# Context attention: value projections moved between steps, and sums of probabilities over four key tiles joined on GpSimd

## The edit

Sums are made by TensorE only in the steps of odd j and the last of a quad; before an odd one GpSimd adds the `added` of the step before to that of its own. The value projections move from steps 3, 9, 10, 16, 17, 23, 24 to 1, 8, 10, 15, 17, 22, 24; the two transposes of the context and the output projection each come one step later.

```diff
+    def summed(self, j):
+        return self.own or j % 2 == 1 or j == len(self.pairs) - 1
+    def joined(self, j):
+        return not self.own and j % 2 == 1
...
-            put(15, 1, "ctx", j=0)
+            put(16, 1, "ctx", j=0)
             put(19, 2, "x_turned")
-            put(22, 1, "ctx", j=1)
-        for j, i in enumerate((3, 9, 10, 16, 17, 23, 24)):
+            put(23, 1, "ctx", j=1)
+        for j, i in enumerate((1, 8, 10, 15, 17, 22, 24)):
             prepare(i, 1, True, "v", j=j)
...
-        proj_at = (2, 2)
+        proj_at = (3, 2)
...
-        if pv:
+        if pv and s.summed(steps[k][1]):
             plan.append(Ev("sums", s=s, g=steps[k][0], j=steps[k][1], i=zero + k))
...
         if e.kind == "mix":
             e.free = summed.get(e.i - ADDS32)
+            e.adds = adds
             if s.pairs[e.j][1] - s.pairs[e.j][0] == 2:
-                added[e.i] = len(added) + 1
+                adds += 1 + s.joined(e.j)
+                added[e.i] = adds
...
         if e.kind == "sums":
-            summed[e.i] = len(summed) + 1
+            sums += 1
+            summed[e.i] = sums
+            if s.joined(e.j):
+                summed[e.i - 1] = sums
             e.added = added.get(e.i)
...
                     if e.free:
                         pool.wait_ge(S["sums"], e.free)
+                    if not own and e.adds:
+                        pool.wait_ge(S["added"], e.adds)
                     pool.tensor_tensor(added[:, e.i % ADDS32, :, :], probs[:, b, :, 0, :], probs[:, b, :, 1, :],
                                        ALU.add).then_inc(S["added"], 1)
+                    if s.joined(e.j):
+                        pool.wait_ge(S["added"], e.adds + 1)
+                        pool.tensor_tensor(added[:, e.i % ADDS32, :, :], added[:, e.i % ADDS32, :, :],
+                                           added[:, (e.i - 1) % ADDS32, :, :], ALU.add).then_inc(S["added"], 1)
```

More of the change, by code:

```diff
@@ L966, in schedule32 @@
     plan = [e for cur in range(-2, BATCH + 1) for e in segment32(s, cur)]
-    n = u = casts = takes = 0
+    n = u = casts = takes = adds = sums = 0
     used, uses = [0, 0, 0], [0, 0, 0]
```

## The program it belongs to

```python
def _mha(x, y, ..., causal):                  # here x: 256 x 128, y: context, 1601 x 64
    xn = _ln(x, lnx_g, lnx_b)
    yn = _ln(y, lny_g, lny_b)
    q = jnp.einsum('bsc,hcd->bhsd', xn, wq)   # H = 16 heads, D = 32
    k = jnp.einsum('btc,hcd->bhtd', yn, wk)
    v = jnp.einsum('btc,hcd->bhtd', yn, wv)
    a = jax.nn.softmax(jnp.einsum('bhsd,bhtd->bhst', q, k) * D ** (-0.5), axis=-1)
    o = jnp.einsum('bhst,bhtd->bhsd', a, v)
    ...
```

## The kernel as it stood

| | |
|---|---|
| time, median of 3 runs | 7793.97 us (7776.19 to 7797.02) |
| profiled execution: its own time | 7805.02 us |
| profiled execution: span | 7803.3 us |
| busy over the span | PE 89%, DVE 76%, ACT 64%, POOL 30% |
| context attention of layer 2 | additions on GpSimd run from 4027.6 to 5950.7 us |
| TensorE busy in 4300 to 5500 us | 1113.43 us of 1200 |
| VectorE, ScalarE, GpSimd busy there | 862.88, 732.03 and 669.15 us |
| granted TensorE clock there | 1.00 |

### One profiled run, no edit

The page is one execution under the profiler, slowest core; times in us unless marked ns, Lnnn a source line. Parts: engine busy times, 40 slices in busy tenths (PEclk is TensorE's granted clock), DMA queues, the critical chain, the costliest instruction groups (busy, mean ns, idle before and its releaser), DMA issues. The chain is left out here.

```text
span 7803.3 us, 186325 instructions
## 1 busy us (share of the span) xinstructions
PE 6932.4 (89%) x73814; PEld 3133.2 (40%) x73814; DVE 5893.4 (76%) x12885; ACT 4967.2 (64%) x9846; POOL 2320.7 (30%) x2368
## 2 busy tenths in 40 slices
PE   6999999977999998788769999999997789999979
PEld 2333333353333333344424444444444433333335
DVE  6888888856989987677657777777775379989955
ACT  4777888734888885444335656656654158888842
POOL 1222222111122120244435555555555112122100
PEclk9999999987999999788879999999999689999989
DMA  4444443104443431000100000000001153443400
GB/s 99 90 99 95 92 89 85 42 28 97 87 96 75 102 89 25 28 15 17 37 24 10 6 10 9 7 10 7 6 3 45 31 109 84 86 97 74 98 23 14
DMA packets 319830, 417.82 MB, mean 54 GB/s; under 512 B 56533, under 2 KB 238054, under 8 KB 318969
## 3 DMA queue, kind: packets, MB, share of 16 engines
q1 hardware_dynamic: 317432, 405.36, 23.0%
q10 hardware_dynamic: 1536, 0.53, 0.0%
HBM read 225.41 MB, written 174.66 MB: 51 GB/s over the span
## 5 line engine op out<-in xcount | busy, mean ns | idle before, releaser
L688 ACT ACTIVATE a_probs<-scores_ps 128x512 f32<-128x512 f32 (+2 forms) x5248 | 2821.3, 591 | 358.5 <-PE scores_ps L608 266.4
L747 DVE TENSOR_REDUCE a_unit_max<-bank 128x1 f32<-128x512 f32 x3072 | 2003.5, 683 | 180.0 <-PE bank L595 145.5
L625 PE MATMUL bank<-a_probs,a_v_sb 128*9 128x256 f32 (+1 forms) x20992 | 1615.9, 380 | 29.3 <-ACT a_out_sb L695 20.3
L1294 ACT ACTIVATE cross_probs<-scores_ps 128x512 f32<-128x512 f32 (+1 forms) x1792 | 869.5, 571 | 602.2 <-PE scores_ps L1189 601.7
L608 PE MATMUL scores_ps<-a_stack 64*128 64x256 bf16 (+1 forms) x10496 | 1131.5, 275 | 63.1 <-ACT a_probs L688 55.8
L747 DVE TENSOR_REDUCE a_unit_max<-scores_ps 128x1 f32<-128x512 f32 x1536 | 1049.8, 683 | 162.4 <-PE scores_ps L595 145.2
L1376 DVE TENSOR_REDUCE cross_unit_max<-bank 128x1 f32<-128x512 f32 x1536 | 981.7, 685 | 245.8 <-PE bank L1175 242.6
L595 PE MATMUL bank<-a_stack 63*128 63x512 bf16 (+2 forms) x3413 | 1039.2, 372 | 5.8 <-DVE a_unit_max L747 1.3
L1460 POOL TENSOR_TENSOR cross_added<-cross_probs 128x1024 f32<-128x1024 f32 x384 | 905.8, 2359 | 395.9 <-PE bank L1222 330.7
L608 PEld LDWEIGHTS scores_ps<-a_stack 64*128 64x128 bf16 (+1 forms) x10496 | 373.1, 96 | 994.8 <-ACT a_probs L688 833.8
L512 POOL CAST a_parts<-a_qk 128x512 bf16<-128x512 f32 (+3 forms) x225 | 118.0, 525 | 1893.7 <-ACT a_qk L707 1814.1
(11 more groups left out here) (421 smaller groups left out, 9975.2 us busy)
## 6 DMA issues: line engine op xcount, KB each, us to landing
a_stack_dram<-a_parts SPq DMA_DIRECT2D x288, 400.2 KB, 4.3
a_stack<-a_stack_dram SPq DMA_DIRECT2D x256, 348.2 KB, 8.1
a_stack<-a_stack_dram SPq DMA_DIRECT2D x128, 444.2 KB, 9.8
a_ctxT<-in_ctxT SPq DMA_DIRECT2D x48, 400.2 KB, 5.0
a_stack_dram<-a_parts SPq DMA_DIRECT2D x288, 64.0 KB, 2.6
a_stack_dram<-a_parts SPq DMA_DIRECT2D x96, 128.0 KB, 2.7
f_x<-x_after_dram SPq DMA_DIRECT2D x32, 256.0 KB, 3.3
x_after_dram<-a_res SPq DMA_DIRECT2D x48, 128.0 KB, 4.6
```

Source lines behind the costliest of these rows:

```text
L625: ins = pe.matmul(out_bank[32 * h:32 * h + V8, q0:TOK], v[0:n, e.t, 4 * e.g + h, :], A.probs[0:n, held, o + q0:o + TOK], start=(e.t == 0), ...
L688: act.activation(by_pair(A.probs[0:n, b, a * 512:(a + 1) * 512])[:, :, q0:TOK], by_pair(score_bank[(2 * e.i + a) % 3][0:n, :])[:, :, q0:TO ...
L747: ins = dve.tensor_reduce(unit_max[:, e.g % 2, qt, 2 * a + j, c:c + 1], bank[:, 0:e.s.chunks[c][1]], AX.X, ALU.max)
L1294: act.activation(probs[0:n, b, h, 0:m, :].rearrange("p m q -> p (m q)"), score_bank[h][0:n, 0:m * TOK], ACT.Exp, scale=scale).then_inc(S[" ...
```

## Timing with the edit

The edit hardly moved the run time (-0.49%).

The changed kernel takes 7753.44 us (median of 20 runs, 7724.36 to 7780.32); the kernel before, in 20 runs, 7791.57 us. The ratio is 0.9951, 95% interval 0.9941 to 0.9962: 38 us faster, where 90 were forecast. The two profiled executions are 63 us apart, 44 of them in the context attention; the rest lies in stages that the change leaves as they are.

The account below looks back on a forecast made before the run. TensorE was taken to bound the context attention; -109 us for sums, -31 for the value projection and +50 given back made -90 us, likeliest 7704 us, range 7655 to 7770.

Parts of the forecast that it names:

- The sums: Context attention: sums of three of seven key-tile pairs leave TensorE, 192 groups at 0.57 us each, -109 us.
- time would be given back: Context attention: scores wait more often for ScalarE's exponentials, and the reciprocal step has less TensorE work, +50 us.
- The value projection: Leaves the step with the reciprocal: half of about 62 us of bank waits in the stage gained, -31 us.
- GpSimd: Context attention: 192 more additions of 2.36 us, 453 us on top of 906, with room on average.
- the tight place: GpSimd's cast of q, behind the fifth addition, expected within 0.3 us of when TensorE needs it.
- The way to the slower side: Joins late in every quad, q cast and sums about 3 us late, TensorE waits 64 times: +190 us; slower 0.07.

## Afterwards

### Why the prediction was wrong

The kernel became 38 us faster, ratio 0.9951 (0.9941 to 0.9962), and all of it comes from the new places of value projections, context transposes and output projection: with these alone it took 0.9941 (0.9923 to 0.9959) of the time before, and the context stage 1881.5 us, against 1927.3 before and 1883.3 with the full change. Dropping 192 groups of sums (the matmuls with ones that add up the exponentials) brought no time, although it took about 80 us of busy time from TensorE. The measured time lies within the forecast range, 7655 to 7770 us, by the width of that range: the largest term of the sum came out at nothing.

**The sums, forecast at -109 us: this step failed.** It took the 0.57 us by which a group moved the next instruction, times 192, as time of the stage. But each dropped group had stood in front of something that TensorE then waits for:

- In the step with keys (the fifth of a quad's seven, 4.57 us before and after) the next matmul for the row maxima needs the PSUM bank that VectorE's copy frees; 0.59 us of idle time replaced the sums.
- In the quad's last step (3.57 us before and after) the next scores wait for the transposed maxima and ScalarE's copy of them: they start 0.14 to 0.15 us after the end of that copy in every quad, with the sums and without.
- In the step with the reciprocal (the third) TensorE waits for banks that VectorE frees only behind reciprocal and multiplication; with the sums gone the wait there went from 1.0 to 1.4 us in two quads of four, and the step stayed 4.33 us long. In the two quads that turn the context in that step it got shorter, by 13 us in all. As much was lost again, 14 us, in the step behind it: with the full change the granted clock fell to its 1.2 GHz level ten times in the stage, each time behind a wait of 1.4 us. Nine of these steps then took 6.2 us instead of 4.56, or 6.8 instead of 5.34. With the placements alone the clock never fell there.

The prediction did foresee that time would be given back and put 50 us on it; it was all 109. It also named the wrong place: more waits on the exponentials were expected. With the sums dropped and everything else in its old place there were no more of them (18.2 us in 1200, against 20.2 before), and with the full change none in the list.

**The value projection, forecast at -31 us: right in mechanism.** All placements together brought 46 us of the stage: the step with the reciprocal went from 6.04 to 4.56 us, the one before it from 3.57 to 4.07 and the one after from 4.47 to 4.66. In the three quads of a batch in which a value projection left the step with the reciprocal, 36 us were gained in all (9 in the one where nothing else moved); this is the forecast 31. The other 10 us came in the first quad, where the output projection left that step, and the sum had no term for this. The wait that stays behind the reciprocal was foreseen (half the gain was taken off for it). What helped, and was not counted, is the idle time that the step before had, 0.66 us on average: of the projection's work, over 1 us, only 0.50 us shows there.

**GpSimd: right.** The joining additions were forecast at 453 us and took 462, and without them the kernel takes the same 1883.3 us in the stage. GpSimd's cast of the queries, named as the tight place, came in time: no wait of TensorE on GpSimd is among those of 1200 us, and in the whole stage there is one, of 3.3 us for a joining addition at its very end.

**The way to the slower side, joining additions so late in every quad that TensorE stands for them, at +190 us, did not happen here, but its neighbour was close.** With the joined sums in the old places the kernel took 1.0199 of the time before. Not because TensorE waited for a join: additions of GpSimd, most of them joining ones, held up VectorE's multiplication behind the reciprocal in 42 of 64 quads, to up to 2.36 us instead of 0.43, TensorE waited up to 3.4 us for a bank, and its clock was halved for the steps behind. Without the joining additions 1.0064 is left, with the multiplication at 0.43 us in every quad: of 65 us in the stage 58 are in the step behind the reciprocal's, where the clock fell. So the two halves of the change are not independent: the placements are what makes the joined sums harmless.

That the place of a sum decides its worth was shown by dropping, in the new placements, the three other groups of each quad instead: 7711.03 us, ratio 0.9885 (0.9868 to 0.9902). Against the placements alone, where the clock didn't fall either, the stage is 39 us shorter: 14 in the step with the queries, the sixth of a quad (4.00 to 3.77 us), 19 in the last (3.57 to 3.27), 6 in the fourth, and none in the first, though a group was dropped there too. Half of GpSimd's pair additions are gone in that kernel as well; that this brought some of it was not tested by itself, but leaving out 462 us of joining additions had brought nothing.

### What to carry to other kernels

Before time is credited for taking work off the busiest engine, look at what its next instruction waits for: where another engine's copy or reduction frees the bank only as the removed work would end, the work was filler and its removal is worth nothing. Count it by step, from the start of one step to that of the next. When idle time is added to TensorE where it is near its limit, ask also what it does to the granted clock, and when an addition moves to GpSimd, which VectorE instruction with two operands in SBUF will run beside it.

### What the runs showed of the hardware

- The granted clock fell after short waits in a stage in which TensorE was busy for 87 to 94% of the time, and not after every one. The kernel before has 28 waits of about 1.5 us in the stage, and the clock fell behind two of them; the full change has 31 of 1.42 us, and it fell behind ten; with the placements alone no wait is over 1.34 us, and it never fell. With the sums dropped in the old places and no joining additions, TensorE stood idle for 1.50 and 0.56 us in one step, and the next 7.7 us were granted 0.56 of 2.4 GHz, which is mostly the 1.2 GHz level; there are 25 such stretches, and the steps behind the reciprocal's, where most of them lie, are 58 us longer in all. The Trainium skill, page "TensorE: Matmul & The Clock Gate", section "HAM oscillation — how this bites in real kernels", tells of a kernel in which a repeated wait sends each following burst of matmuls back to the slow clock. The steps behind the waits agree (0.56 and 0.53 granted), but here the waits were short and only some of them had this effect.
- VectorE's multiplication of two tiles in SBUF (128x256 f32) takes 0.43 us alone and up to 2.36 us beside a GpSimd addition of two SBUF tiles: started at 4800.76, it ended at 4802.89, 0.28 us after GpSimd's addition, and so it was in all 42 cases, whether 0.5 or 2.1 us of the addition were left. The one that starts first is the one that goes on: in a step of the full change the multiplication started at 4722.06, and the joining addition that started within it took 2.50 us instead of 2.35. VectorE's reductions out of PSUM stayed at 0.68 us throughout. The Trainium skill, page "SBUF — State Buffer", section "Who interferes with whom", says that a VectorE instruction with both inputs in SBUF contends with a GpSimd instruction that reads SBUF, and that of two that contend the one issued later blocks until the other is done; the 2.13 us agree.

```profile
4722.06 0.43 DVE L1411 TENSOR_TENSOR cross_attnT<-cross_out_sb,cross_inv 128x256 f32<-128x256 f32 x1
4722.19 2.50 POOL L1479 TENSOR_TENSOR cross_added<-cross_added 128x1024 f32<-128x1024 f32 x1
```
